# Attention in windows: three score banks and three maxima banks of 512 columns in place of two and two pairs

### What does this kernel compute?

```python
AREAS, HEADS = 4, 8
qkv = jnp.einsum('balc,adc->bald', xa, W_in) + b_in[None, :, None, :]
q, k, v = jnp.split(qkv, 3, axis=-1)          # then 8 heads of 32
scores = jnp.einsum('balhd,bamhd->bahlm', q * scale, k)
attn = jax.nn.softmax(scores, axis=-1)
o = jnp.einsum('bahlm,bamhd->balhd', attn, v).reshape(b, A, L, c)
o = jnp.einsum('balc,adc->bald', o, W_out) + b_out[None, :, None, :]
y = o + xa
mu = jnp.mean(y, axis=-1, keepdims=True)
var = jnp.mean((y - mu) ** 2, axis=-1, keepdims=True)
y = (y - mu) * jax.lax.rsqrt(var + EPS) * gamma + beta
```

### Which lines change?

Scores go through three banks in turn, by their running number. The two pairs of maxima banks become three single banks; each half chunk of 512 columns is its own unit, with its own semaphore count, its own reduction into `row_half`, and the wait for the bank that was used three halves before. After the last chunk of a step a small reduction (128x16x2 to 128x16, minimum of the negated maxima) makes `row_neg`, and the transposition waits for that. TensorE's order and the number of its products stay as they were.

```diff
--- before.py
+++ after.py
@@ -29,6 +29,7 @@
 SLOTS = STEPS * KEYS
 ADDS = KEYS - 2
 LEAD = 3
+BANKS = 3
 PRING = 4
 QROWS = 3 * DH
 ROWS = QROWS + 2
@@ -184,6 +185,7 @@
         ident = sb("ident", [P, P])
         ones = sb("ones", [P, DH])
         mean_w = sb("mean_w", [P, DH])
+        row_half = sb("row_half", [P, 2, CHUNKS, 2])
         row_neg = sb("row_neg", [P, 2, CHUNKS])
         max_hi = sb("max_hi", [CHUNKS, P], F32R)
         max_lo = sb("max_lo", [CHUNKS, P], F32R)
@@ -196,8 +198,8 @@
         split = [None] + [[probs[:, (2 * a - 1 + k) % PRING, 0:WCOLS] for k in range(2)] for a in (1, 2)]
         split.append([spare[:, k * WCOLS:(k + 1) * WCOLS] for k in range(2)])
 
-        ps_m = ctx.enter_context(nc.psum_tensor("ps_m", [P, 2, TOKENS], F32))
-        ps_s = ctx.enter_context(nc.psum_tensor("ps_s", [P, 2, HALF], F32))
+        ps_m = ctx.enter_context(nc.psum_tensor("ps_m", [P, BANKS, HALF], F32))
+        ps_s = ctx.enter_context(nc.psum_tensor("ps_s", [P, BANKS, HALF], F32))
         ps_o = ctx.enter_context(nc.psum_tensor("ps_o", [P, HALF], F32))
         ps_x = ctx.enter_context(nc.psum_tensor("ps_x", [P, HALF], F32))
 
@@ -225,6 +227,7 @@
         pv_done = sem("pv_done")
         chunk_done = sem("chunk_done")
         chunk_maxed = sem("chunk_maxed")
+        rows_maxed = sem("rows_maxed")
         max_hi_made = sem("max_hi_made")
         summed = sem("summed")
         tail_used = sem("tail_used")
@@ -247,7 +250,7 @@
         N_X, N_W, N_RES, N_CROWS, N_STAT = 16, 16, 16, 32 * STEPS, 2 * 64
         N_BUILT = 64 * GROUPS
         N_S = N_E = GH * SLOTS
-        N_CHUNK = CHUNKS * STEPS
+        N_CHUNK = 2 * CHUNKS * STEPS
         N_SUM = 2 * ADDS * STEPS
 
         def x_bank(turn, n):
@@ -501,7 +504,7 @@
                         act.wait_ge(tail_used, p.at(STEPS, bs + 1))
                     else:
                         act.wait_ge(summed, p.at(N_SUM, 2 * (bs * ADDS + max(bt, 1))))
-                act.activation(probs[:, u % PRING, j * HALF:(j + 1) * HALF], ps_s[:, j % 2, :], ACT.Exp,
+                act.activation(probs[:, u % PRING, j * HALF:(j + 1) * HALF], ps_s[:, p.at(N_S, GH * u + j) % BANKS, :], ACT.Exp,
                                scale=SCALE).then_inc(exp_done, 1)
 
             def emit(turn):
@@ -623,9 +626,15 @@
                 if not exists:
                     return
                 c = 2 * part + i
-                dve.wait_ge(chunk_done, pair.at(N_CHUNK, step * CHUNKS + c + 1))
-                dve.tensor_reduce(row_neg[:, step % 2, c:c + 1], ps_m[:, c % 2, :], mybir.AxisListType.X, ALU.max,
-                                  negate=True).then_inc(chunk_maxed, 1)
+                for mh in range(2):
+                    k = pair.at(N_CHUNK, 2 * (step * CHUNKS + c) + mh)
+                    dve.wait_ge(chunk_done, k + 1)
+                    dve.tensor_reduce(row_half[:, step % 2, c, mh:mh + 1], ps_m[:, k % BANKS, :], mybir.AxisListType.X,
+                                      ALU.max, negate=True).then_inc(chunk_maxed, 1)
+                if c == CHUNKS - 1:
+                    dve.wait_ge(chunk_maxed, pair.at(N_CHUNK, 2 * CHUNKS * (step + 1)))
+                    dve.tensor_reduce(row_neg[:, step % 2, :], row_half[:, step % 2, :, :], mybir.AxisListType.X,
+                                      ALU.min).then_inc(rows_maxed, 1)
 
             def emit(turn):
                 for u in range(SLOTS):
@@ -653,9 +662,9 @@
                 if t == 0 and j == 0:
                     pe.wait_ge(crows_loaded, p.at(N_CROWS, 32 * (s + 1)))
                 c = GH * u + j
-                if c >= 2 or p.off > 0:
-                    pe.wait_ge(exp_done, p.at(N_E, c - 1))
-                pe.matmul(ps_s[:, j % 2, :], k_stack[0:ROWS, s // 2, j, t * P:(t + 1) * P],
+                if c >= BANKS or p.off > 0:
+                    pe.wait_ge(exp_done, p.at(N_E, c - BANKS + 1))
+                pe.matmul(ps_s[:, p.at(N_S, c) % BANKS, :], k_stack[0:ROWS, s // 2, j, t * P:(t + 1) * P],
                           q_stack[0:ROWS, s // 2, s % 2, j, :], start=True, stop=True).then_inc(scores_done, 1)
 
             def max_half(turn, u, i, mh):
@@ -664,17 +673,13 @@
                     return
                 c = 2 * part + i
                 g, j, lt = step // 2, c // QTILES, c % QTILES
-                if mh == 0:
-                    if step % 2 == 0 and lt == 0:
-                        pe.wait_ge(built[j], pair.at(N_BUILT, 64 * (g + 1)))
-                    k = step * CHUNKS + c
-                    if k >= 2 or not (pair.reg is None and pair.off == 0):
-                        pe.wait_ge(chunk_maxed, pair.at(N_CHUNK, k - 1))
-                ins = pe.matmul(ps_m[:, c % 2, mh * HALF:(mh + 1) * HALF],
-                                q_stack[0:QROWS, g, step % 2, j, lt * P:(lt + 1) * P],
-                                k_stack[0:QROWS, g, j, mh * HALF:(mh + 1) * HALF], start=True, stop=True)
-                if mh == 1:
-                    ins.then_inc(chunk_done, 1)
+                if mh == 0 and step % 2 == 0 and lt == 0:
+                    pe.wait_ge(built[j], pair.at(N_BUILT, 64 * (g + 1)))
+                k = pair.at(N_CHUNK, 2 * (step * CHUNKS + c) + mh)
+                if k >= BANKS:
+                    pe.wait_ge(chunk_maxed, k - BANKS + 1)
+                pe.matmul(ps_m[:, k % BANKS, :], q_stack[0:QROWS, g, step % 2, j, lt * P:(lt + 1) * P],
+                          k_stack[0:QROWS, g, j, mh * HALF:(mh + 1) * HALF], start=True, stop=True).then_inc(chunk_done, 1)
 
             def weighted(pair, parity, u):
                 s, t = u // KEYS, u % KEYS
@@ -761,7 +766,7 @@
                                             xt[:, t, kt * P:(kt + 1) * P], wt[:, t, 2 * CHANNELS:3 * CHANNELS],
                                             start=(t == 0 and k == 0), stop=(t == CT - 1 and k == len(TERMS) - 1))
                 elif kind == "maxrow":
-                    pe.wait_ge(chunk_maxed, pair.at(N_CHUNK, CHUNKS * (i + 1)))
+                    pe.wait_ge(rows_maxed, pair.at(STEPS, i + 1))
                     ins = pe.transpose(bank[0:CHUNKS, 0:P], row_neg[:, i % 2, :], ident[:, :])
                 if part == 1 or kind not in IN_PARTS:
                     ins.then_inc(x_filled, 1)
```

### What did one profiled run look like?

How to read it: one execution, slowest core, us unless ns; L and a number is a source line. 1 busy time by engine, 2 the same in 40 slices (tenths; PEclk the granted TensorE clock), 3 DMA queues, 4 the chain that set the end, 5 groups by cost and what they waited for, 6 DMA issues and landing times.

```text
span 4303.6 us, 62248 instructions
## 1 busy us (share of the span) xinstructions
PE 4157.5 (97%) x23200; PEld 2370.6 (55%) x23200; DVE 3262.8 (76%) x3333; ACT 2710.2 (63%) x4899; POOL 3672.2 (85%) x1609
## 2 busy tenths in 40 slices
PE   7999999999999999999999999999999999999996
PEld 5555555555555555555555555555555555555552
DVE  6777777777777777777777777777787777777772
ACT  3666666666666666666666666666666666666663
POOL 3988888888889888888888898888888888988885
PEclk8999999999999999999999999999999999999997
DMA  5324323333233243233332332432433323323321
GB/s 165 79 70 99 66 74 94 83 81 94 64 92 94 70 99 70 70 94 90 88 85 63 88 94 70 99 70 70 109 78 88 88 60 86 94 70 98 70 60 40
DMA packets 173196, 356.56 MB, mean 83 GB/s; under 512 B 32992, under 2 KB 72032, under 8 KB 172896
## 3 DMA queue, kind: packets, MB, share of 16 engines
q1 hardware_dynamic: 172896, 352.58, 33.2%
HBM read 77.21 MB, written 38.27 MB: 27 GB/s over the span
## 4 chain that ended last, share of the span: by engine, by line
PE 70%; DVE 16%; issue 5%; ACT 5%; POOL 2%; DMA 1%; SPq 0%; POOLq 0%; ACTq 0%
PE ps_s L658 19%; PE ps_m L673 18%; PE ps_o L686 17%; DVE row_neg L627 7%; PE ps_x L749 7%; PE ps_x L730 5%; ACT probs L504 5%; POOL sums L425 2%; DVE y L611 2%; DVE y L608 2%; DVE x_lo L603 1%; DVE parts L541 1%; PE ps_x L738 1%; PE ps_x L760 1%; DVE inv_sum L572 1%
## 5 line engine op out<-in xcount | busy, mean ns | idle before, releaser
L425 POOL TENSOR_TENSOR sums<-sums,probs 128x1024 f32<-128x1024 f32 x1280 | 3005.7, 2387 | 5.2 <-ACT probs L504 5.2
L504 ACT ACTIVATE probs<-ps_s 128x512 f32<-128x512 f32 x4096 | 2291.8, 598 | 1101.5 <-PE ps_s L658 1092.6
L627 DVE TENSOR_REDUCE row_neg<-ps_m 128x1 f32<-128x1024 f32 x2048 | 2432.8, 1213 | 606.5 <-PE ps_m L673 603.1
L658 PE MATMUL ps_s<-q_stack,k_stack 98*128 98x512 f32 x4096 | 1567.9, 438 | 26.9 <-ACT probs L504 14.8
L673 PE MATMUL ps_m<-k_stack,q_stack 96*128 96x512 f32 x4096 | 1150.9, 399 | 17.1 <-DVE row_neg L627 10.4
L425 POOL TENSOR_TENSOR sums<-probs 128x1024 f32<-128x1024 f32 x256 | 607.2, 2391 | 584.7 <-ACT probs L504 584.7
L658 PEld LDWEIGHTS ps_s<-q_stack,k_stack 98*128 98x128 f32 x4096 | 738.0, 189 | 623.9 <-ACT probs L504 321.8
L686 PE MATMUL ps_o<-probs,v 128*32 128x512 f32 x8192 | 989.1, 601 | 0.0
L673 PEld LDWEIGHTS ps_m<-k_stack,q_stack 96*128 96x128 f32 x4096 | 768.0, 190 | 222.5 <-DVE row_neg L627 68.0
L686 PEld LDWEIGHTS ps_o<-probs,v 128*32 128x32 f32 x8192 | 214.2, 109 | 452.4 <-issue 429.6
L730 PE MATMUL ps_x<-attn,wo 128*128 128x512 f32 x512 | 261.4, 613 | 3.5 <-DVE attn L576 2.7
(11 more groups left out here) (88 smaller groups left out, 2164.3 us busy)
## 6 DMA issues: line engine op xcount, KB each, us to landing
q_stack<-parts SPq DMA_DIRECT2D x256, 256.0 KB, 4.1
k_stack<-parts SPq DMA_DIRECT2D x256, 256.0 KB, 4.4
scratch<-in_x SPq DMA_DIRECT2D x32, 1024.0 KB, 7.1
q_stack<-parts SPq DMA_DIRECT2D x256, 128.0 KB, 4.5
k_stack<-parts SPq DMA_DIRECT2D x256, 128.0 KB, 4.0
y<-in_x SPq DMA_DIRECT2D x32, 1024.0 KB, 4.9
scratch<-stat_q SPq DMA_DIRECT2D x256, 128.0 KB, 2.7
out_y<-y SPq DMA_DIRECT2D x32, 1024.0 KB, 4.2
```

Of the source, the lines that this page charges most:

```text
L425: pool.tensor_tensor(acc, first, probs[:, u % PRING, cols], ALU.add).then_inc(summed, 1)
L504: act.activation(probs[:, u % PRING, j * HALF:(j + 1) * HALF], ps_s[:, j % 2, :], ACT.Exp, scale=SCALE).then_inc(exp_done, 1)
L627: dve.tensor_reduce(row_neg[:, step % 2, c:c + 1], ps_m[:, c % 2, :], mybir.AxisListType.X, ALU.max, negate=True).then_inc(chunk_maxed, 1)
L658: pe.matmul(ps_s[:, j % 2, :], k_stack[0:ROWS, s // 2, j, t * P:(t + 1) * P], q_stack[0:ROWS, s // 2, s % 2, j, :], start=True, stop=True) ...
```

### How long did it take before?

| | before |
|---|---|
| median of 3 runs | 4304.29 us (4301.78 to 4307.34) |
| profiled execution | 4305.46 us, span 4303.6 us |
| TensorE products busy | 4157.5 us (97%) |
| TensorE weight loads busy | 2370.6 us (55%) |
| VectorE busy | 3262.8 us (76%) |
| ScalarE busy | 2710.2 us (63%) |
| GpSimd busy | 3672.2 us (85%) |
| TensorE's mean granted clock | 0.988 |

### Faster or slower?

New time over old: 1.0972, so slower.

The changed kernel takes 4723.28 us (4722.07 to 4726.32) against 4305.53 us (4301.78 to 4307.34) beside it: ratio 1.0972, 95% interval 1.0954 to 1.0989, 417.8 us slower.

A forecast was written before the change was run, and what follows sets the result against it. TensorE, 97% busy in a fixed order, was taken to bound the kernel. The terms summed as 4304 - 230 (score waits) - 120 (other waits) + 655 (added wait) + 60 (VectorE late) = about 4670 us, range 4510 to 4810.

The forecast's parts named there:

- The mechanism of the added wait: TensorE's fourth maxima half waits for its own slot's first reduction, starting at 1.33 instead of 0.69 us: 655 us over 1,024 slots.
- Other waits fall as the slots grow: Longer slots remove VectorE's old waits (68.0 us) and part of the wait for GpSimd's sums (105.7 us): 120 us off.
- VectorE late from other work: Where VectorE is late from other work, the fourth maxima half waits longer: some 60 us added in all.
- The growth of VectorE's work: VectorE goes from 1,213 ns per chunk to two reductions of about 660: +110 us in all, about 75% busy.
- The gain of the third score bank: Score loads no longer wait behind the exponential, as score c needs only exponential c-3: 200 to 260 us off.
- The strongest other way: First-reduction wait mostly absorbed by vanishing waits in the slots, only score waits' removal counts: about 4130 us; chance of faster 0.04.

### Why was the prediction right, and which of its sizes were not?

The time was forecast at 4670 us, slower, with a range of 4510 to 4810; it came out at 4723.3 us against 4305.5 before. The direction and the main mechanism were right; that the total came so near is luck, as one term was 170 us too large and another 91 us too large the other way.

**The main cause** is a wait that the third, single maxima bank leaves in TensorE's fixed order. Each slot issues four halves of 512 columns back to back. With three banks the fourth must wait until VectorE has emptied the first half's bank, in the same slot. With the same reductions on four single banks (and two for scores) the kernel took 4296.9 us; with three single banks, and nothing else changed, 4783.5 us. That one bank is worth 486.6 us. The third score bank gave 60.2 us back, down to the 4723.3 us of the change.

The kernels between the one before and the changed one give the size of each step. The last two steps each differ from their neighbour in the number of banks alone:

| step | us |
|---|---|
| before (in the runs beside these) | 4304.7 |
| reductions of 512 columns, a small one per step, four single banks | -7.8 |
| three maxima banks instead of four | +486.6 |
| three score banks instead of two | -60.2 |
| the changed kernel | 4723.3 |

**The mechanism of the added wait: right, and its size near.** Forecast was a first reduction that starts 0.43 us after the first half, takes about 0.66 us, and lets the fourth half out 0.64 us late in each of 1,024 slots, 655 us. The trace shows a start 0.43 us after (2010.69 against 2010.26 in the timeline after), 0.681 us per reduction, and a load that stands idle for 0.75 us in nearly every slot. Of that 0.58 us is lost: score 2 starts 1.51 us after the first half, where it is 0.93 us with four banks (in the slot after it 1.52 us; over 1,017 slots the median is 1.52 against 0.93). 0.58 x 1,024 = 594 us, an estimate. The load that follows comes 0.11 us after the late one instead of the usual 0.235, and so makes up part. The page "TensorE: Matmul & The Clock Gate" of the Trainium skill, in its section "Architectural detail: the array is 16× 32×32, not 1× 128×128", says that TensorE's queue can pull weight loads ahead of products in flight; the short distance after the wait agrees.

Two more runs bear it out. With the fourth half moved behind score 3 and all else kept, VectorE's work too, the kernel took 4318.7 us. With reductions that took 64 of 512 columns (224 ns instead of 681) it took 4319.5 us; that run cuts VectorE's work as well, and shows that the wait goes with the length of one reduction: the idle time before the fourth half's load fell from 0.75 to 0.29 us.

**Other waits fall as the slots grow: near in size.** Forecast were 120 us off, for the old waits for reductions (68.0 us) and part of those for GpSimd's sums (105.7 us). The added wait took about 624 us (the 594, and some 30 where the reduction came late, of which the next point tells), and the kernel lost 486.6, so about 137 us were made up. From four maxima banks to three, the load waits for GpSimd's sums went from 104.3 to 2.2 us; those for exponentials, which the forecast had not counted here, went from 324.6 to 253.1. How much each gave back was not measured.

**VectorE late from other work, 60 us more of waits: too much.** The waits for reductions are 797.9 us, and 0.75 x 1,024 are 768 of them, so about 30 us are left. The growth of VectorE's work beside it was given as 110 us, but two of 660 ns for one of 1,213 ns in 2,048 chunks are 219 us; the trace has 133.4 us more, as reductions in a row overlap. By itself this work costs nothing: the kernel that has it on four banks is 7.8 us faster than before.

**The gain of the third score bank: the step that failed.** Forecast were 200 to 260 us, taken as the load waits behind exponentials, 321.8 us, less 0.045 us for each of the 993 (277 us), and less a part for overlap. It was 60.2 us; 56.7 us with short reductions; 42.1 us with the fourth half moved. Two things were wrong in it. First, the third bank did not have all these waits to remove. The longer slots alone had brought them down to 253.1 us, and with the third bank 141.0 us stay, so it removed 112.1 us. Those that stay are of one kind: in each kernel a score load right behind the products with v has 0.84 us idle, whoever is named as the releaser. Before, 104 of the 993 waits are of 0.80 to 0.90 us and hold 87.5 us; in the changed kernel 131 of them make up 109.8 of its 141.0 us.

Second, the idle time of a weight load is not a stop of the products: 112.1 us of it were worth 60.2 us. Before, 609 of the 993 waits are under 0.25 us. Two places of the kernel before show what they are (start, length, engine; the idle time and the releaser in brackets):

```profile
2008.45 1.03 PE L658 MATMUL ps_s<-q_stack,k_stack 98*128 98x512 f32 x2
2008.85 0.19 PEld L658 LDWEIGHTS ps_s<-q_stack,k_stack 98*128 98x128 f32 x1 [0.24 <-issue]
...
2018.89 1.03 PE L658 MATMUL ps_s<-q_stack,k_stack 98*128 98x512 f32 x2
2019.30 0.19 PEld L658 LDWEIGHTS ps_s<-q_stack,k_stack 98*128 98x128 f32 x1 [0.24 <-ACT probs L504]
```

And two more show what a short and a longer wait cost:

```profile
2003.17 0.65 PE L658 MATMUL ps_s<-q_stack,k_stack 98*128 98x512 f32 x2
2003.33 0.19 PEld L658 LDWEIGHTS ps_s<-q_stack,k_stack 98*128 98x128 f32 x1 [0.19 <-ACT probs L504]
...
2011.42 1.00 PE L658 MATMUL ps_s<-q_stack,k_stack 98*128 98x512 f32 x2
...
2011.92 0.19 PEld L658 LDWEIGHTS ps_s<-q_stack,k_stack 98*128 98x128 f32 x1 [0.41 <-ACT probs L504]
```

In the first two places both pairs of scores take 1.03 us with 0.24 us idle before the second load. One is put down to an exponential and the other to nothing: that wait costs nothing. Where the idle time was 0.19 us, two scores took 0.65 us (at 2003.17) against 0.63 without it (at 2013.19), so 0.02 us. Longer ones such as the 0.41 us at 2011.92 stopped the products: the two scores there took 1.00 us, 0.37 us more. Waits of 0.40 to 0.45 us came 124 times before, and 0.37 x 124 = 46 us, an estimate for most of the 60 us.

With the fourth half moved the third bank removed far more idle time, 293.5 us (386.1 less 92.6), for only 42.1 us. There the waits for reductions rose by 207.6 us and those for sums by 39.3 us, so part of the gain was waited for elsewhere.

So that term was nearly four times too large (230 us against 60, 170 us), and the total came near because another erred the other way: the added wait took about 624 us, not 655 + 60 = 715 us (91 us). With the score bank's 60 us and all else as forecast, the sum would have been 4840 us, outside the range.

**The strongest other way, about 4130 us,** supposed that the new wait would be absorbed by older ones. About 137 of 624 us were. Its figure does not follow from its own terms either: 4304 less 200 to 260 us is 4044 to 4104.

### What carries over to other kernels?

Count the banks of a ring against the burst that the fixed order sends into it: a ring shorter than the burst makes TensorE wait for a consumer in the middle of it, once per burst, for as long as the consumer needs for one bank, even where that consumer has time to spare: VectorE was 72% busy. Here two pairs became three singles, four halves of depth became three, and it cost 487 us. If a bank has to go, break the burst: other products between its third and fourth member gave 404.6 us back. And price a removed wait, here of the score banks, by the distance of the products with and without it, not by the idle time of the weight loads.

### What did the runs show of the hardware beyond expectation?

- A reduction from PSUM took 681 ns for 512 columns and 224 ns for 64: 457 ns for 448 columns, 1.02 ns each, which leaves some 160 ns fixed, an estimate; by it one of 1,024 columns takes 1,204 ns, and 1,213 ns were measured. Reductions in a row overlap: four of 512 took 2.49 us, 0.62 us each. Two of 512 in place of one of 1,024 so cost 133.4 us of VectorE's time in 2,048 chunks, 65 ns each, and none of the kernel's.
- The same gap was in nearly every slot. The page "Perfetto Trace Analysis" of the Trainium skill, in its section "Optimization Strategy", says that one gap repeated on the engine that should be saturated can mean too little SBUF or PSUM for the next tile. The 0.75 us before the fourth half's load, which went with one more bank, agree.
- Busy time of TensorE's products says little of waiting: it rose by 161.7 us after the change (4157.5 to 4319.2 us) for the same 23,200 products at the same clock, as a product's length covers part of a wait. The same page, in "Identifying the Most-Contended Engine", judges TensorE by the arithmetic it does against its peak and by the busy share of its weight loads instead; here that share fell from 55% to 49%, with the longer time.
